# Value projection in fp32r: both weight halves as one 256-column operand, two token tiles a bank

### What is the reference?

```python
# layer 0, on xf = group_norm(x) as (b, c, n)
q = einsum('oc,bcn->bon', Wq, xf) + bq
k = einsum('oc,bcn->bon', Wk, xf) + bk
v = einsum('oc,bcn->bon', Wv, xf) + bv
attn = softmax(einsum('bci,bcj->bij', q, k))
out = einsum('bcj,bij->bci', v, attn)
x = x + gamma * out + xf * sigmoid(relu(mean(xf) @ se_w1.T) @ se_w2.T)
# layer 1, on tokens t = (b, n, c)
s = layer_norm(t);  t = t + softmax(s @ s.T) @ s
u = layer_norm(t);  t = t + top-2-of-8 mixture of experts (u @ expert_w + expert_b)
```

### What does the change do?

The halves of Wv lie side by side in `w_split`, so `wv_pair` is one 256-column operand. A value step now does two token tiles: for each, `xg_hi` times the pair and `xg_lo` times the pair, which leaves 256 columns a tile (the products with Wv_hi, and those with Wv_lo) and a full bank of 512 a step. ScalarE copies the first halves to `v_hi`; VectorE takes `v_hi` from the first halves into `v_rest`, and then adds the second halves of the bank and writes `v_lo`. The product lo x lo is thus computed too. There are nine steps an image in place of six, and they stand in other slots.

```diff
--- before.py
+++ after.py
@@ -129,8 +129,9 @@
 O1_SLOTS = [20, 29, 38, 40]
 PROJECT_SLOTS = {1: [('xg', 0)], 2: [('xg', 1)], 3: [('kproj', 0)], 4: [('xg', 2)], 5: [('kproj', 1)], 6: [('kproj', 2)],
                  7: [('kproj', 3)], 8: [('kproj', 4)], 9: [('kproj', 5)], 10: [('qproj', 0), ('vproj', 0)],
-                 12: [('vproj', 1)], 16: [('base', 0)], 18: [('vproj', 2)], 19: [('vproj', 3), ('qproj', 1)],
-                 20: [('vproj', 4), ('vproj', 5)], 21: [('base', 1)], 35: [('base', 2)]}
+                 11: [('vproj', 1)], 12: [('vproj', 2)], 13: [('vproj', 3)], 16: [('base', 0), ('vproj', 4)],
+                 18: [('vproj', 5)], 19: [('vproj', 6), ('qproj', 1)], 20: [('vproj', 7)], 21: [('base', 1), ('vproj', 8)],
+                 35: [('base', 2)]}
 
 EARLY_SLOTS = [([12, 14, 15, 16, 17], 18, [19, 21, 22]), ([21, 21, 23, 23, 24], 25, [25, 26, 27]), ([25, 26, 27, 27, 30], 31,
                [32, 34, 37])]
@@ -171,7 +172,7 @@
           ("score", 0, 0, 0, 1), ("kproj", 0, 5), ("score", 0, 0, 0, 2), ("score", 0, 0, 0, 3), ("score", 0, 0, 0, 4),
           ("row_max", 0, 0, 0), ("exp", 0, 0, 0, 0)]
     rest = {8: [("gn_norm", 0)], 10: [("se_in", 0)], 13: [("se_out", 0)]}
-    merge(rest, {j: [("vproj", 0, m)] for j, m in {5: 0, 6: 1, 7: 2, 8: 3, 10: 4, 12: 5}.items()})
+    merge(rest, {j: [("vproj", 0, m)] for j, m in {5: 0, 6: 1, 7: 2, 8: 3, 9: 4, 10: 5, 11: 6, 12: 7, 13: 8}.items()})
     return s + [step for j in range(len(QC), NT)
                 for step in (attention0(0, 0, j) if j > len(QC) else []) + rest.get(j, [])]
 
@@ -250,7 +251,7 @@
         "ut": "u_lo_ready", "router": "logit_max_ready", "expert": "expert_added", "scaled": "terms_ready",
         "yt": "y_chan_ready"}
 
-CHAINED = {"stat": 1, "gn_dev": 2, "se_out": 6, "rowsum": 3, "ot": 2, "ln": 6, "o1add": 5, "uln": 6, "router": 8, "gates": 3,
+CHAINED = {"stat": 1, "gn_dev": 2, "se_out": 6, "rowsum": 3, "ot": 2, "ln": 6, "o1add": 5, "uln": 6, "vproj": 1, "router": 8, "gates": 3,
            "expert": 3, "lnapply": 2, "uapply": 2}
 
 
@@ -319,8 +320,10 @@
         shift = sb("shift", [128, 1])
         plus_one = sb("plus_one", [128, 1])
         minus_one = sb("minus_one", [128, 1])
-        w_hi = sb("w_hi", [128, 3, 128], F32R)
-        w_lo = sb("w_lo", [128, 3, 128], F32R)
+        w_split = sb("w_split", [128, 6, 128], F32R)
+        w_hi = w_split[:, 0:3, :]
+        wv_lo, wqk_lo = w_split[:, 3, :], w_split[:, 4:6, :]
+        wv_pair = w_split[:, 2:4, :].rearrange("p a w -> p (a w)")
         biases = sb("biases", [128, 5])
         se_sb = sb("se_sb", [128, RED + 128])
         w1_sb, w2_sb = se_sb[:, 0:RED], se_sb[0:RED, RED:RED + 128]
@@ -357,6 +360,7 @@
         o_chan = y_out[:, 0, :]
         p_rows = row_space[:, 0:5 * NTOK].rearrange("p (s w) -> p s w", s=5)
         terms = p_rows[:, 2, LW:LW + 2 * 5 * 128].rearrange("p (s a w) -> p s a w", s=2, a=5)
+        v_rest = p_rows[:, 2, NTOK - 256:NTOK].rearrange("p (t w) -> p t w", t=2)
         ones = t_late[:, 0, :]
         p1_f = p_rows[:, 0, 0:2 * LW].rearrange("p (s w) -> p s w", s=2)
         o1_chan = [p_rows[:, 2, 0:LW], p_rows[:, 0, 2 * LW:3 * LW]]
@@ -496,6 +500,10 @@
 
             return {4: 1, 5: 0}.get(m, m % 2)
 
+        def value_halves(step):
+
+            return ring_bank(step)[:, 0:512].rearrange("p (t a w) -> p t a w", t=2, a=2)
+
         def filled(step):
 
             return at(ring_full, *step)
@@ -652,8 +660,7 @@
                     act.wait_ge(ring_full, filled(step))
                     if m == 0 and b:
                         act.wait_ge(pv_done, at(pv_done, "pv", b - 1, NB - 1, NT - 1))
-                    act.activation(v_hi[:, TPB * m:TPB * (m + 1), :], tiled(ring_bank(step)[:, 0:BW]), ACT.Copy)\
-                        .then_inc(v_hi_ready, 1)
+                    act.activation(v_hi[:, 2 * m:2 * (m + 1), :], value_halves(step)[:, :, 0, :], ACT.Copy).then_inc(v_hi_ready, 1)
                 elif kind == "foldsplit":
                     act.wait_ge(bias_folded, 1)
                     act.activation(rw_pair[:, 0, :], rw_stage, ACT.Copy).then_inc(e_hi_ready, 1)
@@ -805,7 +812,8 @@
                     dve.bn_aggr(gn_mv[:, :], gn_raw[:, :, :]).then_inc(gn_stats_ready, 1)
                     if not b:
                         dve.wait_ge(w_hi_ready, 1)
-                        dve.tensor_tensor(w_lo[:, :, :], w_stage, w_hi[:, :, :], ALU.subtract).then_inc(w_lo_ready, 1)
+                        dve.tensor_tensor(wqk_lo, w_stage[:, 0:2, :], w_hi[:, 0:2, :], ALU.subtract).then_inc(w_lo_ready, 1)
+                        dve.tensor_tensor(wv_lo, w_stage[:, 2, :], w_hi[:, 2, :], ALU.subtract).then_inc(w_lo_ready, 1)
                         dve.wait_ge(biases_loaded, 16)
                         dve.tensor_tensor(biases[:, 4:5], biases[:, 2:3], biases[:, 3:4], ALU.mult).then_inc(w_lo_ready, 1)
                 elif kind == "fold":
@@ -846,7 +854,7 @@
                 elif kind == "se_out":
                     dve.wait_ge(se_exp_ready, at(se_exp_ready, *step))
                     if not b:
-                        dve.wait_ge(w_lo_ready, 2)
+                        dve.wait_ge(w_lo_ready, 3)
                     link(dve.tensor_scalar(se_tmp, se_e, 1.0, None, ALU.add))
                     dve.wait_ge(vector_chain, chained(step, links[0]))
                     link(dve.reciprocal(ysig, se_tmp))
@@ -893,8 +901,12 @@
                 elif kind == "vproj":
                     m = step[2]
                     dve.wait_ge(v_hi_ready, at(v_hi_ready, *step))
-                    dve.tensor_tensor(v_lo[:, TPB * m:TPB * (m + 1), :], tiled(ring_bank(step)[:, 0:BW]),
-                                      v_hi[:, TPB * m:TPB * (m + 1), :], ALU.subtract).then_inc(v_lo_ready, 1)
+                    if m:
+                        dve.wait_ge(v_lo_ready, at(v_lo_ready, "vproj", b, m - 1))
+                    link(dve.tensor_tensor(v_rest, value_halves(step)[:, :, 0, :], v_hi[:, 2 * m:2 * (m + 1), :], ALU.subtract))
+                    dve.wait_ge(vector_chain, chained(step, links[0]))
+                    dve.tensor_tensor(v_lo[:, 2 * m:2 * (m + 1), :], v_rest, value_halves(step)[:, :, 1, :],
+                                      ALU.add).then_inc(v_lo_ready, 1)
                 elif kind == "score":
                     n, r, c = step[2:]
                     a, w = QC[c]
@@ -1118,7 +1130,7 @@
 
             def project(out, m, w):
                 cols = slice(m * BW, (m + 1) * BW)
-                return three(out, w_hi[:, w, :], w_lo[:, w, :], xg_hi[:, cols], xg_lo[:, cols])
+                return three(out, w_hi[:, w, :], wqk_lo[:, w, :], xg_hi[:, cols], xg_lo[:, cols])
 
             def take(step):
                 kind, b = step[0], step[1]
@@ -1159,17 +1171,18 @@
                     m = step[2]
                     pe.wait_ge(xg_lo_ready, at(xg_lo_ready, "xg", b, m // 2))
                     if not b and not m:
-                        pe.wait_ge(w_lo_ready, 1)
+                        pe.wait_ge(w_lo_ready, 2)
                     wait_ring(step)
                     project(ring_bank(step)[:, 0:BW], m, 1).then_inc(ring_full, 1)
                 elif kind == "vproj":
                     m = step[2]
-                    pe.wait_ge(xg_lo_ready, at(xg_lo_ready, "xg", b, m // 2))
+                    pe.wait_ge(xg_lo_ready, at(xg_lo_ready, "xg", b, m // TPB))
                     wait_ring(step)
-                    for k in range(TPB):
-                        tile = slice((TPB * m + k) * 128, (TPB * m + k + 1) * 128)
-                        ins = three(ring_bank(step)[:, k * 128:(k + 1) * 128], xg_hi[:, tile], xg_lo[:, tile],
-                                    w_hi[:, 2, :], w_lo[:, 2, :])
+                    for k in range(2):
+                        tile = slice((2 * m + k) * 128, (2 * m + k + 1) * 128)
+                        out = ring_bank(step)[:, k * 256:(k + 1) * 256]
+                        pe.matmul(out, xg_hi[:, tile], wv_pair, start=True, stop=False)
+                        ins = pe.matmul(out, xg_lo[:, tile], wv_pair, start=False, stop=True)
                     ins.then_inc(ring_full, 1)
                 elif kind == "baset":
                     m = step[2]
@@ -1199,8 +1212,8 @@
                             pe.wait_ge(o_chan_ready, at(o_chan_ready, "oevac", b, n - 1))
                         elif b:
                             pe.wait_ge(o1_chan_ready, at(o1_chan_ready, "o1evac", b - 1, LB - 1))
-                    if n == 0 and j % TPB == 0:
-                        pe.wait_ge(v_lo_ready, at(v_lo_ready, "vproj", b, j // TPB))
+                    if n == 0 and j % 2 == 0:
+                        pe.wait_ge(v_lo_ready, at(v_lo_ready, "vproj", b, j // 2))
                     three(ps[:, 5, 0:BW], v_hi[:, j, :], v_lo[:, j, :], pt_hi[:, slot, :], pt_lo[:, slot, :],
                           start=j == 0, stop=j == NT - 1).then_inc(pv_done, 1)
                 elif kind == "ot":
```

### Where does the old version spend its time?

How to read it: one execution, slowest core, us unless ns; L and a number is a source line. 1 busy time by engine, 2 the same in 40 slices (tenths; PEclk the granted TensorE clock), 3 DMA queues, 4 the chain that set the end, 5 groups by cost and what they waited for, 6 DMA issues and landing times.

```text
span 2654.7 us, 46190 instructions
## 1 busy us (share of the span) xinstructions
PE 2580.9 (97%) x15334; PEld 2374.7 (89%) x15334; DVE 2111.8 (80%) x6216; ACT 1945.9 (73%) x3732; POOL 453.8 (17%) x840
## 2 busy tenths in 40 slices
PE   7999999999999999999999999999999999999996
PEld 5889998899988998889988899888998899988995
DVE  6886788878888688886788877888778876887675
ACT  4767876778677786777866778677786778767784
POOL 0000221012210131101311014010240002300124
PEclk9999999999999999999999999999999999999998
DMA  1000000000000000000000000000000000000000
GB/s 38 1 19 1 4 10 1 22 4 7 7 1 22 4 7 7 22 1 4 10 4 22 1 4 10 4 22 1 4 10 4 22 1 4 13 1 4 1 10 13
DMA packets 11323, 23.17 MB, mean 9 GB/s; under 512 B 1360, under 2 KB 7760, under 8 KB 11088
## 3 DMA queue, kind: packets, MB, share of 16 engines
q1 hardware_dynamic: 11088, 20.20, 2.2%
HBM read 10.76 MB, written 9.44 MB: 8 GB/s over the span
## 4 chain that ended last, share of the span: by engine, by line
PE 79%; DVE 8%; ACT 8%; issue 4%; POOL 1%; DMA 0%; ACTq 0%; SPq 0%; POOLq 0%; DVEq 0%
PE ps L1103 22%; PE ps L1105 22%; PE ps L1104 22%; PE ps L1116 12%; ACT row_space L681 3%; DVE row_space L913 2%; DVE pt_lo L928 2%; ACT row_space L727 1%; ACT pt_hi L692 1%; DVE tn_tok L979 1%; ACT xg_hi L636 1%; DVE pt_lo L1002 0%; ACT pt_hi L736 0%; PE ps L1261 0%; DVE gn_raw L800 0%
## 5 line engine op out<-in xcount | busy, mean ns | idle before, releaser
L692 ACT ACTIVATE pt_hi<-ps 128x384 fp32r<-128x384 f32 x864 | 420.9, 489 | 305.7 <-PE ps L1116 303.3
L928 DVE TENSOR_TENSOR pt_lo<-ps,pt_hi 128x384 fp32r<-128x384 f32 x864 | 473.5, 553 | 153.3 <-ACT pt_hi L692 147.0
L1002 DVE TENSOR_TENSOR pt_lo<-row_space,pt_hi 128x768 fp32r<-128x768 f32 x432 | 419.2, 972 | 149.1 <-ACT pt_hi L736 148.5
L727 ACT ACTIVATE row_space<-ps,shift 128x768 f32<-128x768 f32 x432 | 390.2, 903 | 167.6 <-PE ps L1105 164.4
L913 DVE TENSOR_SCALAR_CACHE_REDUCE row_space<-ps 128x512 f32<-128x512 f32 (+1 forms) x720 | 450.8, 631 | 55.6 <-PE ps L1105 49.3
L1116 PE MATMUL ps<-ident,row_space 128*128 128x128 f32 x2736 | 447.4, 273 | 14.0 <-ACT row_space L681 12.7
L681 ACT ACTIVATE row_space<-row_space,negmax 128x512 f32<-128x512 f32 (+2 forms) x432 | 403.6, 934 | 63.7 <-DVE negmax L922 63.7
L1116 PEld LDWEIGHTS ps<-ident,row_space 128*128 128x128 f32 x2736 | 343.0, 140 | 97.7 <-ACT row_space L681 25.8
L736 ACT ACTIVATE pt_hi<-row_space 128x768 fp32r<-128x768 f32 x432 | 366.3, 848 | 40.7 <-PE ps L1105 1.1
L1103 PE MATMUL ps<-pt_hi,v_hi 128*128 128x384 f32 x864 | 357.4, 414 | 8.5 <-ACT y_out L701 7.7
L1103 PE MATMUL ps<-xt_hi 128*128 128x384 f32 x864 | 302.5, 350 | 0.0
(11 more groups left out here) (174 smaller groups left out, 5133.4 us busy)
## 6 DMA issues: line engine op xcount, KB each, us to landing
x_chan<-x SPq DMA_DIRECT2D x24, 384.0 KB, 3.9
y<-y_out SPq DMA_DIRECT2D x48, 192.0 KB, 1.9
t_tok<-eb SPq DMA_DIRECT2D x1, 516.0 KB, 5.6
t_tok<-ew SPq DMA_DIRECT2D x1, 516.0 KB, 6.5
row_space<-wqkv SPq DMA_DIRECT2D x1, 192.0 KB, 3.3
se_sb<-se SPq DMA_DIRECT2D x1, 68.0 KB, 4.7
biases<-channel SPq DMA_DIRECT2D x1, 2.0 KB, 4.9
```

Source lines behind the costliest of these rows:

```text
L692: act.activation(pt_hi[:, slot, :], ring_bank(step)[:, 0:BW], ACT.Copy)\
L727: act.activation(p1_f[:, w % 2, :].rearrange("p (s w) -> p s w", s=2), ps[:, 2 * (w % 2):2 * (w % 2) + 2, 0:BW], ACT.Exp, bias=shift[:, :])\
L928: dve.tensor_tensor(pt_lo[:, slot, :], ring_bank(step)[:, 0:BW], pt_hi[:, slot, :], ALU.subtract).then_inc(pt_lo_ready, 1)
L1002: dve.tensor_tensor(p1_lo[:, w % 3, :], p1_f[:, w % 2, :], p1_hi[:, w % 3, :], ALU.subtract).then_inc(p1_lo_ready, 1)
```

### What were the times without the change?

| | before |
|---|---|
| median of 3 runs | 2655.68 us |
| profiled execution, its own time | 2656.39 us |
| span of its trace | 2654.7 us |
| mean granted TensorE clock | 0.995 |
| TensorE matmul busy | 2580.9 us, 97%, 15334 instructions |
| VectorE busy | 2111.8 us, 80%, 6216 instructions |
| ScalarE busy | 1945.9 us, 73%, 3732 instructions |
| chain that ended last | PE 79%, DVE 8%, ACT 8%, issue 4% |

### What happened to the run time?

Run time went up by 0.85%.

| | before | after |
|---|---|---|
| median of 4 runs | 2656.18 us | 2678.23 us (2677.36 to 2679.26) |
| ratio after / before | | 1.0085, 95% interval 1.0072 to 1.0098 |
| span of the trace | 2654.7 us | 2677.5 us |
| TensorE busy, instructions | 2580.9 us, 15334 | 2574.5 us, 15190 |
| VectorE busy, instructions | 2111.8 us, 6216 | 2142.8 us, 6313 |

A forecast was written before the change was run, and what follows sets the result against it. TensorE was taken to bound the layer-1 attention stage. Six images at +2.7 us, the second at about +0.3 and the first gaining about 1 gave 2655.7 + 16 - 1 = 2671, taken as 2668 us; range 2655 to 2679.

The forecast's parts named there:

- the mechanism: Layer-1 attention stage: with only two ring banks, the third user in a row waits for the first one's subtraction.
- the first image's sign: First image's value projection: claimed a gain of about 1 us.
- The saving on TensorE: Value projection matmuls: 6.0 us an image become 4.3 us, a gain of 1.7 us an image, 13 us in eight images.
- The hold of a bank: Value step's bank: free about 2.4 us after the start; copy 0.37, two VectorE passes 0.43 each, handovers 0.15.
- Slots 13 and 16: Value step before two expert halves (13) or an expert half and a score (16): third user stalls about 1.2 us.
- Slot 21: Value step ahead of two scores: the second score wants its bank at 1.2 us and stalls about 1.2 us.
- Slot 20: The step behind value and query stalls 0.8 us more than before, since ScalarE's output copy comes first.
- A stage: Layer-1 stage: 4.4 us of stalls against 1.7 saved, +2.7 us for each of six images; about +0.3 for the second image.
- The three waits: Stalls of the third ring user in slots 13, 16 and 21, about 1.2 us each.
- The shading: Whole kernel: summed 2671 us taken as 2668, since part of the stalls may overlap waits already there.

### Why was the prediction right in direction and short in size?

The change cost 0.85%, 22 us. The prediction had said slower, 2668 us with a range up to 2679; the kernel took 2678.2 us, at the upper end. It was right in the mechanism and the direction, had the first image's sign wrong, and left out one wait.

The layer-1 attention of an image runs in 54 slots, and the small steps (value steps, scores, expert halves, output transposes) are placed in them. The main cause of the outcome: next to this attention only two PSUM banks are left for all small steps, so the third step in a row waits for the first one's bank. A value step keeps its bank for 2.2 to 3.1 us from its first matmul to its last read, before the change and after it. After it there are nine such steps in place of six, and three of them stand in slots (13, 16 and 21) where TensorE needs that bank again after 1.2 us. TensorE waited 16.0 us in 20 places for the second VectorE pass of a value step, 7.7 us in 7 for the passes on the output transpose's bank, and 3.0 us in 6 for a score read, 26.7 us in all. The kernel before waited 1.1 us in 6 places for a score read and had none of the others. These idle times count from the modelled end of the matmul before. The next one would have started 0.17 us earlier than that (0.40 us of duration against 0.23 us from start to start), so an estimate of the new waits is some 30 us, against 12 us of matmul time saved in seven stages; the trace shows 19.7 us lost there.

The tests: with only three of the nine steps in other slots the kernel took 2663.0 us. The kernel before, with three of its own six steps moved into the slots at issue and its arithmetic untouched, went from 2656.8 to 2666.2 us.

- The saving on TensorE. Said: 6.0 us of 128-column matmuls become 4.3 us of 256-column ones an image. Held: four 256-column matmuls take 0.47 us, nine steps 4.3 us. A slot that got a value step and no wait grew by 0.46 to 0.50 us.
- The hold of a bank. Said: free about 2.4 us after the step's start, with 0.37 us for the copy and 0.43 us for each pass. Held: 0.369 and 0.421 us, and a bank free 2.2 us after the start in slot 16, 2.4 in slot 21 and 2.7 in slot 13. The copy and the passes do not overlap: in slot 16 the copy runs from 573.80 for 0.37 us, and the first pass starts at 574.20. The Trainium skill, "PSUM — Partial Sum Buffer", section "PSUM bank collisions raise a hardware error", counts ScalarE and VectorE reading one bank at once as a collision; the traces here show them only one after the other, since the kernel makes the first pass wait for the copy, and no run has them together.
- Slots 13 and 16. Said: 1.2 us of wait each. Measured: 1.7 and 1.25 us. Slot 13's is larger because it has two waits: VectorE reads the score of slot 12 only behind that slot's two value passes, 0.5 us idle, and then comes the value step's own, 0.7 us idle; for each of the two come the 0.17 us of the modelled end, and some 0.1 us since TensorE restarts slowly after a wait.
- Slot 21. Said: 1.2 us, for the second score behind this slot's value step. Measured: 1.3 us, but the wait that ended most of it is one that the prediction does not have. The first score waited for the output's last pass (1.07 us idle). TensorE had 2.0 us of value work in slot 20 before the change and 0.48 us after it, so it arrives earlier, while VectorE has two value passes, the exponentials' subtraction and the output's six passes to do in a row. With slot 21's value step taken out, 0.84 us of idle time was still there (0.7 us by the starts). The predicted wait was there too, behind it: the value step started at 591.60 us, its second pass ended at 594.04, and the weight load of the second score, at 594.10, waited for it. From 592.78, where that score would have been due, this bank alone would have cost 1.3 us. The two waits ran side by side, so that the size came out right with one of two causes named; that is luck.
- Work taken from TensorE comes back as a wait. With the nine new steps in other slots, two of them in slot 20 and none in slot 21, only 0.13 us of wait was left in slot 21. But in front of the output's transpose in slot 20 TensorE was now idle 0.89 us for a value step's bank; the kernel before lists no such wait.
- Slot 20. Said: 0.8 us more wait than before, behind ScalarE's output copy. Held: from the `pv1` of slot 19 to that of slot 20, a stretch that holds the value work of both slots, the time shrank by 1.27 us where the matmuls alone would have given 2.04, so 0.8 us.
- A stage. Said: +2.7 us for six images and +0.3 for one. Measured: +3.0 to +3.6 us, 3.2 in the mean, and +0.3 us. The three waits sum to 4.3 us and not 3.6, and that is the term that was too small.
- The first image. Said: a gain of about 1 us. Measured: 3.1 us lost before the first layer-1 step, and this is where the prediction went wrong in sign. That first stretch is set by VectorE and not by TensorE: between 30 and 40 us VectorE was busy 9.07 of 10 us in the changed kernel, and TensorE 8.5. Eighteen passes of 0.42 us replace six of 0.56, 4.2 us more. With image 0 alone projected in the old way the offset was gone (0.07 us). By the time from the first score to the sixteenth, 25.8 us before the change and 27.7 and 27.2 in two kernels with the new image 0, the value steps are 1.4 to 1.9 us of it. Another 0.7 us is a first score that started later, before any value step. For the remaining 0.6 us, in a stretch where the granted clock fell, the cause stays open.
- By sum: 6 x 2.7 + 0.3 - 1 = 15.5 us was said before it was shaded down to 12; the trace has 19.7 us in the seven stages and 3.1 ahead of them. The shading, for stalls that would overlap waits already there, went the wrong way: the stages lost more than the sum, though in slot 21 two new waits did overlap.
- The fixed part of a pass. A 128x384 pass takes 556 ns and a 128x256 pass 421 ns: 1.05 ns a column, and 150 ns that do not shrink with the width. Two narrow passes are thus no cheap replacement of a wide one. The Trainium skill, "Vector Engine (DVE) Microarchitecture Reference", section 5.2 on measured stream behaviour, has 1.04 ns a column at one element a cycle; this trace agrees. It puts the fixed part at about 75 ns in a full queue; the durations here show 150 ns, and two dependent passes of a value step start 0.46 us apart.

Left open: whether any placement of the nine steps turns the matmul saving into time. Two were tried, 2663.0 and 2661.7 us, against 2656.8 and 2656.6 us of the kernel before beside them.

### What carries over to other kernels?

Where steps share a short ring of banks, cost a change by how long it holds a bank, from the first matmul to the last read, and look who needs that bank next: here a step of 0.48 us held one for 2.2 to 3.1 us, and the third user in a row paid. Work taken off the busy engine in front of a fixed chain on another engine comes back as a wait there. And the first instance of a loop, where no other work runs beside it, can have another bottleneck than the rest: price it by itself.

### What did the runs show of the hardware?

- An fp32r matmul of 256 columns starts every 0.12 us and one of 128 columns every 0.11 us, with the clock at full speed: half the width saves only 8% of the time. 384 columns take 0.17 us and 512 take 0.23.
- After a wait TensorE does not resume its pace at once: in slot 13 the two matmuls after the first wait start 0.33 us apart, against 0.23 us in a row of the same form.
- In the first image the granted clock falls to its lower level, 1.2 in place of 2.4 GHz, while TensorE waits for exponentials. Between 40 and 50 us its mean was 0.83 of full speed before the change, where TensorE was busy 6.64 of 10 us, and 0.72 after it, where it was busy 4.89 us. At the lower level 512-column matmuls start 0.42 us apart (49.82 and 50.24 us), against 0.23 us at full speed.
